# Moving the fold of a tile's accumulator from DVE to Pool in a factored CIN recommender kernel

### What is the reference?

```python
def _cin_layer(X0, Xi, W, b):
    Wr = W.reshape(H, F0_, Fi)
    return jnp.einsum('hjk,bjd,bkd->bhd', Wr, X0, Xi) + b[None, :, None]
for W, b in Ws:                      # three layers, H = 128
    Xi = _cin_layer(X0, Xi, W, b)
    res.append(Xi.sum(axis=2))
z = jnp.concatenate(res, axis=1)
h = jnp.concatenate([z, dense_ctx], axis=1)
h = jnp.maximum(h @ W_top1 + b_top1, 0.0)
h = jnp.maximum(h @ W_top2 + b_top2, 0.0)
y = h @ W_top3
```

### Which lines change?

Pool folds tiles 0 to 62, each by three additions: columns 0 and 1 to columns 2 and 3, then the two halves, then the bias, which is no longer a column of `acc`. In a group the fold of the tile before stands ahead of Pool's `spread`; that of a group's last tile stands behind the first four pair products (the early pairs) of the group after next. DVE folds tile 63 alone, in a reduction and one addition. `fold before` leaves DVE's order, and ACT no longer writes the bias into `acc`.

```diff
-DVE_ORDER = (("sum before", 8), ("scale", 0), ("sum before", 9), ("scale", 3), ("sum", 1), ("sum", 2),
-             ("fold before", 0), ("sum", 4), ("sum", 3), ("scale", 6), ("sum", 5), ("sum", 7), ("sum", 6))
+DVE_ORDER = (("sum before", 8), ("scale", 0), ("sum before", 9), ("scale", 3), ("sum", 1), ("sum", 2), ("sum", 4), ("sum", 3), ("scale", 6), ("sum", 5), ("sum", 7), ("sum", 6))
...
-        acc = [sb(f"acc{u}", [P, HID, PARTS]) for u in range(2)]
+        acc = [sb(f"acc{u}", [P, HID, BANK_F]) for u in range(2)]
+        halves = [sb(f"halves{u}", [P, HID, 2]) for u in range(2)]
+        whole = [sb(f"whole{u}", [P, HID]) for u in range(2)]
...
+            def fold(T, p):
+
+                pool.wait_ge(summed, (T + 1) * N_SUM)
+                pool.tensor_tensor(halves[p][:, :, :], acc[p][:, :, 0:2], acc[p][:, :, 2:4], ALU.add).then_inc(folded, 1)
+                pool.wait_ge(folded, T * 2 + 1)
+                pool.tensor_tensor(whole[p][:, :], halves[p][:, :, 0], halves[p][:, :, 1], ALU.add).then_inc(folded, 1)
+                if at_least(T, 2):
+                    pool.wait_ge(gram_done, T - 1)
+                pool.wait_ge(folded, T * 2 + 2)
+                pool.tensor_tensor(x2[p][:, :], whole[p][:, :], b1c[:, :], ALU.add).then_inc(x2_ready, 1)
+
             def period(g, u, after):
...
                 for t in range(TILES):
+                    if t > 0:
+                        fold(g * TILES + t - 1, (t + 1) % 2)
...
                     if t == TILES - 1 and after > 1:
                         for c in range(EARLY):
                             pair_chunk(g + 2, c)
+                    if t == TILES - 1:
+                        fold(g * TILES + t, t % 2)
...
             for t in range(TILES):
+                if t > 0:
+                    fold((GROUPS - 1) * TILES + t - 1, (t + 1) % 2)
                 spread(GROUPS - 1, t, 1)
                 split_dense(t)
...
-            act.wait_ge(b1_in, 16)
-            for u in range(2):
-                act.activation(acc[u][:, :, BANK_F], b1c[:, :], ACT.Copy).then_inc(bias_ready, 1)
...
-            def fold(T, t):
-                dve.wait_ge(summed, (T + 1) * N_SUM)
-                if at_least(T, 2):
-                    dve.wait_ge(gram_done, T - 1)
-                dve.tensor_reduce(x2[t % 2][:, :], acc[t % 2][:, :, :], AX.X, ALU.add).then_inc(x2_ready, 1)
...
-            fold(NT - 1, TILES - 1)
+            dve.wait_ge(summed, NT * N_SUM)
+            dve.tensor_reduce(whole[1][:, :], acc[1][:, :, :], AX.X, ALU.add).then_inc(last_whole, 1)
+            dve.wait_ge(gram_done, NT - 2)
+            dve.wait_ge(last_whole, 1)
+            dve.wait_ge(b1_in, 16)
+            dve.wait_ge(x2_ready, NT - 1)
+            dve.tensor_tensor(x2[1][:, :], whole[1][:, :], b1c[:, :], ALU.add).then_inc(x2_ready, 1)
```

More of the change, by code:

```diff
@@ L53 @@
 RING = ACT_RING + DVE_RING
-PARTS = BANK_F + 1
-DVE_ORDER = (("sum before", 8), ("scale", 0), ("sum before", 9), ("scale", 3), ("sum", 1), ("sum", 2),
-             ("fold before", 0), ("sum", 4), ("sum", 3), ("scale", 6), ("sum", 5), ("sum", 7), ("sum", 6))
+DVE_ORDER = (("sum before", 8), ("scale", 0), ("sum before", 9), ("scale", 3), ("sum", 1), ("sum", 2), ("sum", 4), ("sum", 3), ("scale", 6), ("sum", 5), ("sum", 7), ("sum", 6))
 SUM_ORDER = (1, 2, 4, 3, 5, 7, 6, 8, 9)
@@ L226, in tower @@
         summed = sem("summed")
+        folded = sem("folded")
+        last_whole = sem("last_whole")
         x2_ready = sem("x2_ready")
@@ L452, in _ @@
                     gather(u, i)
+            pool.wait_ge(b1_in, 16)
             pool.wait_ge(embq_ready, 1)
@@ L820, in period @@
                         elif at_least(T, 1):
[L821 to L824, removed]
+                            add_bank(T - 1, (t + TILES - 1) % TILES, m)
                         if more and t == TILES - 1 and (kind, m) == ("sum", LOW_AT):
@@ L844, in _ @@
             sum_dims(0)
-            dve.wait_ge(bias_ready, 4)
+            dve.wait_ge(bias_ready, 2)
             period(0, 0, True)
```

### What does the profiler show before the change?

How to read it: one execution, slowest core, us unless ns; L and a number is a source line. 1 busy time by engine, 2 the same in 40 slices (tenths; PEclk the granted TensorE clock), 3 DMA queues, 4 the chain that set the end, 5 groups by cost and what they waited for, 6 DMA issues and landing times.

```text
span 708.7 us, 11925 instructions
## 1 busy us (share of the span) xinstructions
PE 661.5 (93%) x2662; PEld 476.5 (67%) x2662; DVE 593.5 (84%) x958; ACT 560.9 (79%) x1941; POOL 359.0 (51%) x394
## 2 busy tenths in 40 slices
PE   3539999999999999999999999999999999999898
PEld 3425767777776767676767776677767676766684
DVE  3315988999998999899989998999989999999880
ACT  2315888989897988789878987998789888899762
POOL 7640785473828374746556474647473505132700
PEclk9859999999999999999999999999999999999999
DMA  7202551414142232314050504141413131110000
GB/s 275 20 6 56 138 113 13 103 17 100 19 89 30 64 54 50 68 24 95 13 102 8 109 8 107 12 105 13 104 16 87 28 75 30 26 56 1 1 1 0
DMA packets 67394, 39.65 MB, mean 56 GB/s; under 512 B 58646, under 2 KB 61718, under 8 KB 65204
## 3 DMA queue, kind: packets, MB, share of 16 engines
q1 hardware_dynamic: 60463, 37.71, 24.2%
q0 software_dynamic: 5120, 1.29, 2.4%
q10 hardware_dynamic: 1760, 0.15, 0.2%
HBM read 32.80 MB, written 2.40 MB: 50 GB/s over the span
## 4 chain that ended last, share of the span: by engine, by line
PE 73%; ACT 8%; issue 7%; DVE 6%; another core or an unknown queue 2%; DMA 2%; ACTq 1%; SPq 0%; DVEq 0%
PE yb L980 17%; PE yb L981 16%; PE yb L982 16%; PE p L946 12%; ACT yb L625 6%; PE pq L957 4%; DVE acc L804 4%; DMA gram<-in_L_rec_W_dram 2%; PE yb L1086 1%; PE yb L898 1%; PE pq L911 1%; PE p L1058 1%; DVE yb L790 1%; PE p L1054 1%
## 5 line engine op out<-in xcount | busy, mean ns | idle before, releaser
L625 ACT ACTIVATE yb<-yb,x0t 128x128 f32<-128x128 f32 x1728 | 469.1, 382 | 75.6 <-PE yb L982 64.1
L804 DVE TENSOR_TENSOR acc<-acc,yb 128x512 f32<-128x512 f32 (+1 forms) x576 | 385.2, 669 | 43.0 <-ACT yb L625 11.8
L980 PE MATMUL yb<-w1h,x1h 128*128 128x512 f32 (+1 forms) x640 | 315.0, 492 | 10.7 <-DVE acc L804 7.9
L981 PE MATMUL yb<-w1l,x1h 128*128 128x512 f32 (+1 forms) x640 | 247.7, 387 | 0.0
L982 PE MATMUL yb<-w1h,x1l 128*128 128x512 f32 (+1 forms) x640 | 247.7, 387 | 0.0
L477 POOL TENSOR_TENSOR late<-late,x0r 117x512 f32<-117x512 f32 (+1 forms) x105 | 132.1, 1292 | 101.8 <-DMA late<-x_scratch 101.1
L980 PEld LDWEIGHTS yb<-w1h,x1h 128*128 128x128 f32 x640 | 120.0, 188 | 93.4 <-DVE acc L804 57.9
L423 POOL DMA_INDIRECT emb<-in_table_dram,idx x160 | 152.7, 954 | 45.2 <-issue 41.8
L981 PEld LDWEIGHTS yb<-w1l,x1h 128*128 128x128 f32 x640 | 120.7, 189 | 41.0 <-issue 24.8
L982 PEld LDWEIGHTS yb<-w1h,x1l 128*128 128x128 f32 x640 | 120.1, 188 | 24.7
L466 POOL TENSOR_TENSOR bdiag<-mask,x0t 128x312 f32<-128x312 f32 x64 | 45.5, 711 | 156.8 <-PE pq L957 153.6
(11 more groups left out here) (108 smaller groups left out, 332.9 us busy)
## 6 DMA issues: line engine op xcount, KB each, us to landing
late<-x_scratch SPq DMA_DIRECT2D x45, 312.0 KB
late<-x_scratch SPq DMA_DIRECT2D x30, 234.0 KB
emb<-in_table_dram,idx POOLq DMA_INDIRECT x160
gram<-in_L_rec_W_dram SPq DMA_DIRECT2D x1, 2496.0 KB
x_scratch<-x0r SPq DMA_DIRECT2D x15, 156.0 KB
late<-x_scratch SPq DMA_DIRECT2D x15, 156.0 KB
w2t<-in_L_rec_W_dram SPq DMA_DIRECT2D x1, 1280.0 KB
x0t<-embt SPq DMA_DIRECT2D x64, 20.0 KB
```

What stands on the lines that cost most here:

```text
L625: op = act.activation(part, part, ACT.Copy, scale=x0t[u][:, t, j:j + 1])
L804: dve.tensor_tensor(part, part, parts(y_bank(t, m), n), ALU.add).then_inc(summed, 1)
L980: pe.matmul(y[:, 0:w], hi, w1h[:, at:at + w], start=True, stop=False)
L981: pe.matmul(y[:, 0:w], hi, w1l[:, at:at + w], start=False, stop=False)
```

### What were the times without the change?

| | |
|---|---|
| time, median of 3 | 710.64 us |
| the profiled execution | 710.78 us, span 708.7 us |
| PE, DVE, ACT, POOL busy in the span | 661.5, 593.5, 560.9, 359.0 us |
| the same between 300 and 400 us | 98.89, 91.91, 87.15, 53.16 us of 100 |
| chain that ended last | PE 73%, ACT 8%, issue 7%, DVE 6% |
| DVE fold (L810), 128x128 from 128x640 | 64 times, 52.0 us, 812 ns each |
| DVE addition (L804) | 576 times, 385.2 us, 669 ns each |
| POOL spread (L466), 128x312 | 64 times, 711 ns each |
| POOL pair product (L477), 117x512 | 105 times, 1292 ns each |
| layer 0 chunk (L946, two passes), turning of the fields (L911), in the chain | 0.86 us, 0.44 us |

### What was expected?

DVE was taken to pace the loop by about 1 us a group, PE to bound it afterwards; gains of 11 and some 1.5 us, less about 0.3, led from 710.64 to 698.5 us, range 693.5 to 704.5.

### Did it help?

The edit hardly moved the run time (+0.39%).

The changed kernel takes 712.56 us (median of 13 runs, 711.25 to 715.56) and the kernel before 709.66 us; the ratio is 1.0039, with a 95% interval of 1.0023 to 1.0054. It is slower by 0.4%, where 1.7% faster was forecast (698.5 us against 710.64).

A forecast was written before the change was run, and what follows sets the result against it.

The forecast's parts named there:

- 12.2 us of gain: Whole kernel: 11 us in twelve looped groups, some 1.5 us in the last group, less about 0.3 us given back.
- Pool has room: Looped group: early pairs end at 329.74, fold done by 331.5, DVE next needs that accumulator at 336.0 us.
- the 1.7 us that were estimated: Pool's fold of a tile: three additions, estimated from its pair products to take 1.7 us.
- The saving on DVE: DVE in the loop: without the fold two additions become dependent at 0.81 us, saving 0.51 us a tile, 2.0 a group.
- The loop's 11 us: Twelve looped groups: DVE falls to 34.5 us, PE limits at about 35.6, so 12 x 0.9 = 11 us gained.
- Some 1.5 us: Last group, without layer 0 and set by DVE: some 1.5 us gained, until ACT limits.
- The last tile's fold in two steps: End of kernel: the last tile's fold in two dependent steps gives back about 0.3 us.
- The way to the other side that was named: Loop: Pool's SBUF reads double one DVE addition a tile, 14 us more over twelve groups, 724 us; chance of slower 0.06.

### Why was the prediction wrong?

**The main cause of the slower kernel.** The fold of tile 0 stands in Pool's order behind pair products that wait for a DMA until 74.8 us, and behind two gathers and three more pair products. Pool folds tile 0 at 88.6 us, DVE needs its accumulator at 80.8 us and waits 7.9 us, PE waits 5.6 us for the same fold, and up to tile 8 the kernel has lost 83.12 - 77.42 = 5.7 us. With the first two folds placed earlier in Pool's order, and nothing else changed, the wait is 0.15 us and the kernel is faster than before: ratio 0.9919 (0.9895 to 0.9944). With DVE folding these two tiles it is 0.9914. The change as it is has 1.0039 (1.0023 to 1.0054), and 1.0014 (0.9997 to 1.0031) in a later series.

This explains why the kernel got slower, but not the whole distance from the forecast. The prediction added up 12.2 us of gain, and the profiled execution was 2.8 us longer: 15 us apart. Some 6 us of that were lost ahead of the loop; 9.5 us are the loop, where 11 us were forecast and 1.5 came; the end came out some 0.4 us better than forecast.

**"Pool has room" was the step that failed.** The prediction held that Pool would finish each fold before DVE needs the accumulator again. It took one looped group, where the early pairs end at 329.7 us and the fold is needed at 336.0 us, and let it stand for all. In the first group Pool's pair products began only at 74.5 us, and Pool is late rather than early. The trace of before showed it. Its timelines of Pool and of DVE there:

```profile
74.48 5.02 POOL L477 TENSOR_TENSOR late<-late,x0r 117x512 f32<-117x512 f32 x4 [29.55 <-DMA late<-x_scratch]
...
83.01 3.79 POOL L477 TENSOR_TENSOR late<-late,x0r 117x512 f32<-117x512 f32 x3
86.74 0.72 POOL L466 TENSOR_TENSOR bdiag<-mask,x0t 128x312 f32<-128x312 f32 x1
```

```profile
81.12 0.68 DVE L785 TENSOR_TENSOR acc<-yb,x0t 128x512 f32<-128x512 f32 x1
```

The new fold goes in ahead of the spread at 86.74 us and takes the 1.7 us that were estimated, so it ends near 88.4 us; tile 2 began on DVE at 81.12 us. That is 7.3 us late, against 7.57 measured.

**The saving on DVE was right.** The prediction counted 0.51 us a tile and not the 0.72 us that the fold takes from its start to the next addition, since without the fold two additions that depend on each other become neighbours. Where DVE does not wait, a tile went from 8.83 to 8.32 us, 0.51 us less.

**The loop's 11 us were sized too high; this is the second step that failed.** The prediction gave 0.9 us to each of twelve groups, from one group: DVE would fall below PE's 35.5 us, and PE would set the pace. That group is of the kind that has no return of the loop in it (from the second tile of an even group to that of the odd one), and there it held: 36.57 us on the mean of six before and 35.61 in a second profiled execution of the changed kernel, 0.96 us less. Five of the other six hold the loop's return (one turn of the loop is two groups). There ACT stands more than 3 us ahead of a group's first bank, though PE had finished that bank, and what DVE saves there becomes waiting: the gaps of 0.1 us and more between its instructions add up to 3.9 us in such a group before, and to 6.4 us in that second execution. The timeline of ACT before, at one return, and of PE before, the last matmul of that bank:

```profile
290.85 2.15 ACT L625 ACTIVATE yb<-yb,x0t 128x128 f32<-128x128 f32 x8 [3.34 <-PE yb L982]
```

```profile
287.08 0.39 PE L982 MATMUL yb<-w1h,x1l 128*128 128x512 f32 x1
```

These five went from 38.21 to 38.12 us on the mean, so they gave nearly nothing; the sixth, behind the last turn, went from 35.96 to 35.29. 6 x 0.96 + 5 x 0.09 + 0.67 = 6.9 us is what these twelve gave in that second execution, the shortest of its ten. With the fold of all tiles but the last left out, the loop gave 8.8 us against the same trace, and the whole kernel no more than 7.6 us by the medians on one chip. In the first profiled execution of the change it gave only 1.5 us. There ACT began one bank up to 1.5 us late at the third tile of some groups; the second execution does not show that, and its cause is not known.

**The end.** Some 1.5 us were forecast for the last group, and its tiles 60 to 63 gave 1.66 (26.13 and 24.47 us). The last tile's fold in two steps was to give back 0.3 us: from its start to the last product on PE it took 2.01 us where it took 0.88, so 1.13 us more. From the start of tile 63 to the end of the kernel (59.3 us before, 59.6 after) only 0.2 us of that is left. The timeline of DVE after:

```profile
660.54 0.69 DVE L867 TENSOR_REDUCE whole<-acc 128x128 f32<-128x512 f32 x1
661.32 1.18 DVE L872 TENSOR_TENSOR x<-whole,b1c 128x128 f32<-128x128 f32 x1
```

The profile's balance: 0.2 lost ahead of tile 0, 5.7 up to tile 8, then 1.5 and 1.8 gained, and 0.2 lost at the end, in all 2.8 us more; the spans, 711.4 and 708.7 us, say the same to the rounding.

**The way to the other side that was named did not come.** It was that Pool's additions slow DVE's through SBUF. They take 669 ns before and after. With Pool making the same additions for nobody beside the kernel before, the loop took 445.44 us against 446.84; the kernel was slower by 0.28%, and its trace lost 2.4 us in the first two groups, where Pool's early pairs came late. What came true, a wait for Pool in the first group, was not among the prediction's rivals.

### What carries over to other kernels?

Work that is moved to an engine with idle time must be looked up at its place in that engine's order, in the first group as well as in a looped one: an engine that works ahead in the loop may have had no time to do so at the start, and a wait for a DMA there delays all that stands behind it. A rate read off one group holds for that kind of group alone; count the kinds, the one with the loop's return too, before multiplying. And a fold or any other work between two dependent operations of one engine can be worth less than its duration, since it filled part of their wait (here 0.51 us of 0.72).

### What did the runs show of the hardware?

**The clock of PE after a pause.** While PE waited in the first group its granted clock fell, and it came back only behind the pause. Busy time by stretch after (PE, PEld, DVE, ACT, POOL, then PE's clock, the DMA share, GB/s):

```profile
74.00:82.00 8.00, 7.91 (x32) 5.71 (x31) 6.59 (x11) 6.53 (x26) 6.99 (x8) 1.00 0.48 80
82.00:88.60 6.60, 1.06 (x4) 0.38 (x2) 0.00 (x0) 1.60 (x5) 6.13 (x9) 0.73 0.60 197
88.60:92.00 3.40, 3.36 (x8) 2.56 (x9) 3.03 (x5) 0.60 (x3) 2.64 (x4) 0.52 0.02 2
92.00:95.40 3.40, 3.40 (x17) 2.52 (x16) 2.57 (x4) 2.21 (x9) 2.92 (x5) 1.00 0.12 7
```

PE did 1.06 us of work in 6.6 us, and then worked for 3.4 us at 0.52, close to the lower of its two levels (1.2 of 2.4 GHz): matmuls that start 0.23 us apart elsewhere start 0.43 us apart at 90 us. The pause of 5.58 us so cost PE more than its own length. With the first two folds placed earlier PE has no such pause, and its clock is 1.00 in the same stretches.

**A small addition was dearer than a large one.** The bias addition of the last tile, 128x128 with both operands in SBUF, took 1.18 us beside Pool's subtractions, where DVE's 128x512 additions with one operand in PSUM take 0.67 us whether Pool works or not. What this addition takes with Pool at rest no run here shows, but DVE's subtractions of 128x512 at the end of the kernel before, with both operands in SBUF, show both cases, first beside Pool's subtractions and then with Pool at rest:

```profile
664.35 3.48 DVE L862 TENSOR_TENSOR w1l<-gram,w1h 128x512 fp32r<-128x512 f32 x2
674.49 1.28 DVE L862 TENSOR_TENSOR x1l<-gram,x1h 128x512 fp32r<-128x512 f32 x2
```

The Trainium skill, page "SBUF — State Buffer", section "Who interferes with whom", says that a DVE instruction with two SBUF inputs contends with a GpSimd instruction that reads SBUF, and one with at most one SBUF input, outside the two-port modes, does not; these durations agree with it.

**The loop's return.** ACT waited 3.3 to 3.9 us at each of five returns before the change, and PE's matmuls were done by then. The DMA queues of before in the stretch from 282 to 298 us, which holds such a return, show instruction packets:

```profile
q14 instruction: 4, 0.03, 0.7%
```

From 300 to 316 us there are none. They do not stand at returns alone: one falls near 326 us, in the middle of a turn. The Trainium skill, page "Runtime: NRT & Kernel Launch", section "Instruction fetch mechanics", says that a taken branch to code outside the window held forces a fetch before the engine goes on; the place of the packets agrees, but no run here took the return away.
